# Edge items built between the first feature tiles of a graph attention layer

### What is the reference?

```python
def gat_layer(x, src, dst, W, al, ar, b):
    N = x.shape[0]
    feat = (x @ W).reshape(N, HEADS, HEAD_DIM)
    el = jnp.sum(feat * al[None], axis=-1)
    er = jnp.sum(feat * ar[None], axis=-1)
    e = el[src] + er[dst]
    e = jnp.where(e > 0, e, NEG_SLOPE * e)
    m = jax.ops.segment_max(e, dst, num_segments=N)
    a = jnp.exp(e - m[dst])
    denom = jax.ops.segment_sum(a, dst, num_segments=N)
    alpha = a / denom[dst]
    msg = feat[src] * alpha[:, :, None]
    out = jax.ops.segment_sum(msg, dst, num_segments=N) + b.reshape(1, HEADS, HEAD_DIM)
    return jax.nn.relu(out).reshape(N, HID_DIM)

x = x + gat(layernorm(x), src, dst)    # two gat_layers
x = x + ffn0(layernorm(x))             # experts
x = x + mean_of_neighbours(layernorm(x))
x = x + ffn1(layernorm(x))             # experts
```

### Which lines change?

The load of the first dst of each edge tile goes out first on the ScalarE queue, and the SyncE queue waits for it, then loads the layer's weights and after them the node rows in three parts, each with a semaphore of its own; the statistics of a part wait for that part alone. The item arithmetic that needs the gathered rows (`locals_vector`, `locals_tensor`) moves from before the weights to between the second and the third feature tile, and the storing of the keys (`keys_sync`) to before the second table store. A lane is loaded by one DMA with its neighbours' keys instead of three, one lane per tile from the fourth on. The product has six buffers instead of three, in both layers. The items' buffers now lie where the ring of gathered rows comes later. The word per item goes through the ScalarE queue.

```diff
@@ -113,6 +113,8 @@
     RING, LAG = 12, 6
+    FB = 6
+    HOOK = 2
     SUM_BANKS = (6, 7, 3, 1)
@@ -197,26 +199,6 @@
 
...
     pool_set = sem("constants_pool")
@@ -227,7 +209,8 @@
     pads = sem("pads_set")
-    x_landed = sem("x_landed")
+    firsts_landed = sem("edge_firsts_landed")
+    x_landed = [sem(f"x_landed{i}") for i in range(3)]
     rows_landed = sem("edge_rows_landed")
@@ -250,7 +233,7 @@
         g.memset(spare_flat, 0.0).then_inc(pool_set, 1)
-        g.wait_ge(rows_landed, 16 * 5)
+        g.wait_ge(rows_landed, 16 * 4)
         g.wait_ge(items_ready, EDGE_TILES)
@@ -261,59 +244,66 @@
         n_pad = ET * P - E
+        with nc.allow_non_contiguous_dma(reason="the first dst of each edge tile"):
+            a.dma_start(first_i, dr["dst"][0:(ET - 1) * P + 1:P].unsqueeze(0)).then_inc(firsts_landed, 16)
         a.wait_ge(pads, 5)
...
             a.dma_start(rows[E:ET * P].unsqueeze(0), pad[:, 0:n_pad]).then_inc(rows_landed, 16)
-        with nc.allow_non_contiguous_dma(reason="the first dst of each edge tile"):
-            a.dma_start(first_i, dr["dst"][0:(ET - 1) * P + 1:P].unsqueeze(0)).then_inc(rows_landed, 16)
+        a.wait_ge(items_ready, NODE_TILES)
+        with nc.allow_non_contiguous_dma(reason="one word per item"):
+            a.dma_start(item_tile.rearrange("(c p) -> p c", p=P), node_tile_i).then_inc(item_row_landed, 16)
+        a.wait_ge(item_row_landed, 16)
+        a.dma_start(item_tile_row, item_tile[0:NI].unsqueeze(0)).then_inc(item_row_landed, 16)
 
     def items_sync(q):
-        half = (NT - 1) // 2
-        for a, b in ((0, half), (half, NT - 1)):
+        third = ceil_div(NT - 1, 3)
+        q.wait_ge(firsts_landed, 16)
+        weights_sync(q, 0)
+        for i in range(3):
+            a, b = i * third, min(NT - 1, (i + 1) * third)
             q.dma_start(x[:, a:b, :],
-                        dr["x"][a * P:b * P, :].rearrange("(t p) d -> p t d", p=P)).then_inc(x_landed, 16)
+                        dr["x"][a * P:b * P, :].rearrange("(t p) d -> p t d", p=P)).then_inc(x_landed[i], 16)
         q.wait_ge(pads, 1)
-        q.dma_start(x[0:LAST, NT - 1, :], dr["x"][(NT - 1) * P:N, :]).then_inc(x_landed, 16)
-        weights_sync(q, 0)
-        q.wait_ge(items_ready, NODE_TILES)
-        with nc.allow_non_contiguous_dma(reason="one word per item"):
-            q.dma_start(item_tile.rearrange("(c p) -> p c", p=P), node_tile_i).then_inc(item_row_landed, 16)
-        q.wait_ge(item_row_landed, 16)
-        q.dma_start(item_tile_row, item_tile[0:NI].unsqueeze(0)).then_inc(item_row_landed, 16)
+        q.dma_start(x[0:LAST, NT - 1, :], dr["x"][(NT - 1) * P:N, :]).then_inc(x_landed[2], 16)
+
+    def x_part(v, j):
+        third = ceil_div(NT - 1, 3)
+        if j % third == 0 and j < 3 * third:
+            v.wait_ge(x_landed[j // third], 32 if j // third == 2 else 16)
+
+    def keys_sync(q):
         q.wait_ge(items_ready, KEYS_READY)
...
                         dst_f[0:n, c, :]).then_inc(stream_written, 16)
-        q.wait_ge(pads, 5)
         q.dma_start(key_stream[0:1].unsqueeze(0), pad_lane[:, 0:1]).then_inc(stream_written, 16)
...
                     pad_lane[:, 0:(NC * CI - NI) * P + 1]).then_inc(stream_written, 16)
-        q.wait_ge(items_ready, LOCAL16_READY)
         q.dma_start(local_rows.rearrange("(c p e) -> p c e", c=NIC, p=P), local16).then_inc(local_rows_landed, 16)
...
 
-        for at, first, n in ((1, 1, P), (0, 0, 1), (P + 1, P + 1, 1)):
-            view = key_stream[first:first + NC * CI * P].rearrange("(k i e) -> i k e", k=NC, i=CI)
-            for i in range(CI):
-                with nc.allow_non_contiguous_dma(reason="the keys beside a lane's ends"):
-                    q.dma_start(lane_keys[i * H:(i + 1) * H, :, at:at + n],
-                                view[i:i + 1, :, 0:n].to_broadcast([H, NC, n])).then_inc(lanes_landed, 16)
-                yield
+        q.wait_ge(stream_written, 16 * (NIC + 2))
+        for i in range(CI):
+            keys = bass.AP(key_stream.tensor, i * P, [[0, H], [CI * P, NC], [1, P + 2]])
+            q.dma_start(lane_keys[i * H:(i + 1) * H, :, :], keys).then_inc(lanes_landed, 16)
+            yield
 
...
         p.matmul(bank[0][:, 0:ET], ones[0:1, :], first_f, start=True, stop=True).then_inc(items_psum, 1)
+
+    def locals_tensor(p):
         p.wait_ge(items_ready, LOCAL_READY)
         for c in range(NIC):
-            p.transpose(bank[2][:, c * P:(c + 1) * P], local[:, c, :], ident).then_inc(items_psum, 1)
+            p.transpose(bank[6][:, c * P:(c + 1) * P], local[:, c, :], ident).then_inc(items_psum, 1)
         p.wait_ge(items_ready, SRC_READY)
         for c in range(NIC):
-            p.transpose(bank[3][:, c * P:(c + 1) * P], src_f[:, c, :], ident).then_inc(items_psum, 1)
+            p.transpose(bank[7][:, c * P:(c + 1) * P], src_f[:, c, :], ident).then_inc(items_psum, 1)
 
@@ -325,7 +315,7 @@
         v.tensor_scalar(valid_row, iota_item[:, 0:1], float(LAST), None, ALU.is_lt).then_inc(vec_set, 1)
-        v.wait_ge(rows_landed, 16 * 5)
+        v.wait_ge(firsts_landed, 16)
         vo(v.tensor_scalar(first_i, first_i, 7, None, ALU.arith_shift_right))
@@ -337,14 +327,15 @@
         vo.wait()
...
+    def locals_vector(v):
         v.wait_ge(item_rows_landed, 16 * 2 * NIC)
@@ -362,9 +353,9 @@
         v.wait_ge(items_psum, SRC_PSUM)
-        v.tensor_copy(item_src, bank[3][:, 0:NIC * P]).then_inc(items_ready, 1)
+        v.tensor_copy(item_src, bank[7][:, 0:NIC * P]).then_inc(items_ready, 1)
         v.wait_ge(items_psum, LOCAL_PSUM)
-        v.tensor_copy(item_local, bank[2][:, 0:NIC * P]).then_inc(items_ready, 1)
+        v.tensor_copy(item_local, bank[6][:, 0:NIC * P]).then_inc(items_ready, 1)
 
@@ -379,7 +370,7 @@
         vo(v.tensor_copy(sel_item[:, 1, :], sel_item[:, 0, ::-1]))
-        v.wait_ge(lanes_landed, 16 * 3 * CI)
+        v.wait_ge(lanes_landed, 16 * CI)
         first, last = lane_keys[:, :, 1:P + 1], lane_keys[:, :, P + 1]
@@ -460,7 +451,7 @@
     rows_T = arena.take(2, K * P)
-    feats = arena.take(3, ROW)
+    feats = arena.take(FB, ROW)
     arena.used = max(arena.used, after_work)
@@ -473,8 +464,29 @@
     ring_end = [arena.used, arena.used]
-    arena.used = ring_at + NT * D
-    assert arena.used >= items_end
+
+
+    arena.used = ring_at
+    pad_node, pad_far, pad_key = (arena.take(P, dtype=d)[0:1, :] for d in (I32, I32, F32))
...
+    arena.used = max(arena.used, ring_at + NT * D)
     w_raw = [arena.take(K, D)]
...
@@ -564,7 +576,7 @@
 
-        return 16 * (layer * ceil_div(NT - j % 3, 3) + j // 3 + 1)
+        return 16 * (layer * ceil_div(NT - j % FB, FB) + j // FB + 1)
 
@@ -606,21 +618,21 @@
     def gat_sync(q, layer):
-        if layer == 0:
-            q.wait_ge(items_ready, ITEMS)
-            q.wait_ge(stream_written, 16 * (NIC + 2))
-        lane_loads = lanes_sync(q) if layer == 0 else iter(())
+        lane_loads = iter(())
         for j in range(NT):
+            if layer == 0 and j == HOOK - 1:
+                keys_sync(q)
+                lane_loads = lanes_sync(q)
             n = rows_of(j)
             q.wait_ge(feat_kept, 2 * (layer * NT + j) + 1)
-            q.dma_start(tables[layer][j * P:j * P + n, :], feats[0:n, j % 3, :]).then_inc(table_landed[j % 3], 16)
-            next(lane_loads, None)
-            next(lane_loads, None)
+            q.dma_start(tables[layer][j * P:j * P + n, :], feats[0:n, j % FB, :]).then_inc(table_landed[j % FB], 16)
+            if j > HOOK:
+                next(lane_loads, None)
         for load in lane_loads:
...
         q.wait_ge(local_rows_landed, 16)
-        for j in range(NT - 3, NT):
-            q.wait_ge(table_landed[j % 3], table_value(layer, j))
+        for j in range(NT - FB, NT):
+            q.wait_ge(table_landed[j % FB], table_value(layer, j))
         for s in range(NG):
@@ -638,11 +650,14 @@
             g_.wait_ge(items_ready, ITEMS)
+            g_.wait_ge(stream_written, 16 * (NIC + 2))
+            g_.wait_ge(local_rows_landed, 16)
+            g_.wait_ge(item_row_landed, 32)
         else:
...
             g_.memset(spare_flat, 0.0).then_inc(pool_set, 1)
-        for j in range(NT - 3, NT):
-            g_.wait_ge(table_landed[j % 3], table_value(layer, j))
+        for j in range(NT - FB, NT):
+            g_.wait_ge(table_landed[j % FB], table_value(layer, j))
         for s in range(NG):
...
@@ -713,6 +728,8 @@
         for j in range(NT + 1):
+            if layer == 0 and j == HOOK:
+                locals_tensor(p)
             if j < NT:
@@ -844,6 +861,8 @@
         for j in range(NT + 1):
+            if layer == 0 and j == HOOK:
+                locals_vector(v)
             if layer == 0:
@@ -854,9 +873,9 @@
                 v.wait_ge(feat_psum, layer * NT + i + 1)
-                if i >= 3:
-                    v.wait_ge(table_landed[i % 3], table_value(layer, i - 3))
-                v.tensor_copy(feats[:, i % 3, :], fb[:, 0:ROW]).then_inc(feat_kept, 1)
+                if i >= FB:
```

(42 more changed lines are left out.)

### What did one profiled run look like?

One profiled execution on the slowest core, in us unless ns is written; L12 is line 12 of the kernel. 1 busy time (PEld: TensorE's weight loads), 2 busy tenths in 40 slices (PEclk: granted clock), 3 DMA queues, 4 the chain that ended last, 5 costly groups with the idle time before them and its releaser, 6 DMA issues.

```text
span 3176.5 us, 39840 instructions
## 1 busy us (share of the span) xinstructions
PE 2159.2 (68%) x10661; PEld 1739.0 (55%) x10662; DVE 1768.4 (56%) x4215; ACT 1059.0 (33%) x2852; POOL 1939.4 (61%) x1926
## 2 busy tenths in 40 slices
PE   2477767765877777369999999315555556449970
PEld 1255545544555555268889999314343335449960
DVE  4678987883777777924122222255554445614437
ACT  0287556644566666222233333100000001113320
POOL 1477767724777777777776664437777773025337
PEclk9678887776677777669999999659997777569995
DMA  3455455524555555140311111253333333142224
GB/s 84 119 133 134 125 123 135 136 79 120 130 134 135 133 135 134 28 167 1 107 36 38 38 38 34 72 197 113 103 103 103 104 103 63 49 129 72 71 77 135
DMA packets 221542, 315.34 MB, mean 99 GB/s; under 512 B 73552, under 2 KB 167631, under 8 KB 221039
## 3 DMA queue, kind: packets, MB, share of 16 engines
q0 software_dynamic: 83088, 196.26, 23.6%
q1 hardware_dynamic: 137778, 116.14, 12.4%
q10 hardware_dynamic: 460, 0.40, 0.0%
HBM read 276.75 MB, written 36.29 MB: 99 GB/s over the span
## 4 chain that ended last, share of the span: by engine, by line
PE 32%; POOL 13%; issue 4%; DMA 4%; DVE 4%; SPq 2%; ACT 0%; DVEq 0%; another core or an unknown queue 0%; POOLq 0%; ACTq 0%
PE bank L1635 10%; POOL arena L1989 10%; PE bank L1724 10%; PE bank L1677 3%; POOL arena L1509 3%; PE bank L1692 3%; PE bank L2048 2%; DMA arena<-norm_table,arena 2%; PE bank L1656 1%; PE bank L1610 1%; PE bank L1712 1%; PE bank L2015 1%; PE bank L1601 1%; SPq L1469 1%; SPq L1450 1%
## 5 line engine op out<-in xcount | busy, mean ns | idle before, releaser
L651 POOL DMA_INDIRECT arena<-table,arena x830 | 804.9, 970 | 367.4 <-issue 232.4
L787 PE MATMUL bank<-arena 128*128 128x264 f32 x1660 | 616.7, 520 | 184.6 <-DVE arena L983 118.2
L787 PEld LDWEIGHTS bank<-arena 128*128 128x128 f32 x1660 | 387.1, 252 | 297.3 <-DVE arena L958 85.9
L1989 POOL DMA_INDIRECT arena<-norm_table,arena x415 | 403.2, 972 | 171.1 <-issue 119.4
L1261 POOL DMA_INDIRECT sorted_places<-edge_value,edge_place x391 | 396.6, 1014 | 121.2 <-issue 121.2
L1492 POOL DMA_INDIRECT arena<-token_rows,arena x120 | 165.3, 1377 | 385.7 <-PE bank L1712 229.8
L2048 PE MATMUL bank<-arena 128*128 128x258 f32 x830 | 268.3, 479 | 184.8 <-DMA arena<-norm_table,arena 176.5
L1635 PE MATMUL bank<-arena 128*128 128x128 f32 x2816 | 337.6, 277 | 0.2 <-DVE arena L1923 0.2
L1568 ACT ACTIVATE arena<-bank,arena 128x128 f32<-128x128 f32 x704 | 200.6, 368 | 392.9 <-PE bank L1635 392.9
L983 DVE TENSOR_TENSOR arena<-arena,bank 128x264 f32 x830 | 313.6, 423 | 31.1 <-PE bank L787 26.9
L2048 PEld LDWEIGHTS bank<-arena 128*128 128x128 f32 x830 | 185.3, 234 | 261.1 <-DMA arena<-norm_table,arena 219.4
(11 more groups left out here) (303 smaller groups left out, 2995.7 us busy)
## 6 DMA issues: line engine op xcount, KB each, us to landing
arena<-local_rows SPq DMA_DIRECT2D x206, 128.0 KB
arena<-in_L_ffn_w SPq DMA_DIRECT2D x32, 512.0 KB, 8.2
expert_rows<-arena SPq DMA_DIRECT2D x120, 128.0 KB
arena<-table,arena POOLq DMA_INDIRECT x830
arena<-in_L_ffn_W1p SPq DMA_DIRECT2D x8, 1024.0 KB, 15.8
arena<-in_L_ffn_W2p SPq DMA_DIRECT2D x8, 1024.0 KB, 12.3
arena<-norm_table,arena POOLq DMA_INDIRECT x415
table<-arena SPq DMA_DIRECT2D x48, 132.0 KB, 2.5
```

What stands on the lines that cost most here:

```text
L651: g_.indirect_dma_start(out=ring[:, c % (RING * G), :], out_offset=None, in_=tables[layer], in_offset=bass.IndirectOffsetOnAxis(ap=item_sr ...
L787: p.matmul(bank[SUM_BANKS[i % 4]][:, 0:ROW], sum_hot[:, (g % 3) * G + k, :], ring[:, i % (RING * G), :], start=True, stop=True).then_inc(s ...
L1989: g_.indirect_dma_start(out=g_ring[:, (g % 4) * G + k, 0:D], out_offset=None, in_=norm_table, in_offset=bass.IndirectOffsetOnAxis(ap=s_dst ...
```

### How fast was the old version?

| what | before |
|---|---|
| time, median of 3 runs (lowest to highest) | 3184.04 us (3177.92 to 3184.28) |
| profiled execution: its own time, span | 3177.87 us, 3176.5 us |
| TensorE busy, mean granted clock | 2159.2 us (68%), 0.808 |
| VectorE busy | 1768.4 us (56%) |
| ScalarE busy | 1059.0 us (33%) |
| GpSimd busy | 1939.4 us (61%) |
| 0 to 61 us: TensorE, VectorE, GpSimd busy; granted clock | 4.04, 32.25, 14.81 us; 1.00 |
| 61 to 106 us: TensorE, VectorE, GpSimd busy; granted clock | 35.53, 20.20, 0.00 us; 0.92 |
| 106 to 134 us: TensorE, VectorE, GpSimd busy; granted clock | 4.88, 21.13, 19.08 us; 0.63 |

### What did the forecast say?

VectorE was taken to bound the stretch before the first gather; less waiting and a loop of about 43 us start gathers near 79 us, 32 us earlier, and all behind shifts: 3152 us, range 3139 to 3167 us.

### Did it help?

New time over old: 0.9894, so faster.

The changed kernel takes 3150.34 us (median of 4 runs, 3140.38 to 3150.72) against 3182.47 us (4 runs, 3177.92 to 3184.28) for the kernel before: a ratio of 0.9894 with a 95% interval of 0.9871 to 0.9916. It is 32 us faster, or 1.1%.

What follows compares the result with a forecast made beforehand.

Steps and rivals of the forecast that it cites:

- the first gathers near 79 us: First attention layer: GpSimd's gathers start near 79 us, 5 us from loop to last landing included, 32 us earlier.
- The wait for the firsts: Start of VectorE's work: 10.8 us idle goes, the first load being there when the constants are set at 7.9 us.
- The wait for the gathered item rows: Before the first normed row: 12.7 us idle goes, hidden behind about 14 us of extending weights and taking statistics.
- First normed row near 30 us: VectorE, before the tile loop: 60.4 - 10.8 - 12.7 - 6.8 = 30 us, the last term being moved item arithmetic.
- The loop takes about 43 us: First layer's tile loop: 45 us before; about 10 of 17.5 us store waits go, 6.8 arithmetic and 2 refilling come.
- Six buffers and fewer lane loads do it together: First layer's tile loop: six buffers and 16 lane loads instead of 48 take away about 10 us of store waits.
- The second layer's loop, with six buffers, gives perhaps 1 us: Second attention layer's tile loop: six buffers were to gain perhaps 1 us.
- Everything behind shifts as a block: All work after the first gather moves forward together with the 32 us; the masks still take their time there.
- The strongest way to no gain: First layer's loop: TensorE's clock halves, its 35 us grow by about 30, ending near 3182 us; within 0.2% had 0.06.

### Why was the prediction right?

The main cause of the 32 us is that the stretch before the first gather of the first attention layer became 33.6 us shorter (111.6 to 78.0 us in the profiled executions), and all that follows moved forward with it. VectorE had idled there, and the waits that went account for it: 10.8 us for the first dst of each edge tile, 12.7 us for the gathered item rows and 12.6 of 17.5 us for table stores in the loop, less 2.4 us of a new wait for node rows, make 33.7 us. Forecast were 3152 us, in a range of 3139 to 3167, with the first gathers near 79 us; measured were 3150.34 us and 78.0 us. Undone one at a time in the changed kernel, the three parts cost at the first gather:

| what was put back | first gather, us | later by, us | ratio to the kernel before |
|---|---|---|---|
| nothing (the changed kernel) | 78.0 | | 0.9894 (0.9871 to 0.9916) |
| old order of the first loads | 86.0 | 8.0 | 0.9922 (0.9897 to 0.9947) |
| item arithmetic in front of the weights | 90.0 | 12.0 | 0.9922 (0.9901 to 0.9942) |
| three buffers, and each lane loaded in three pieces (48 loads instead of 16) | 89.5 | 11.5 | 0.9930 (0.9910 to 0.9950) |

The three add up to 31.5 of 33.6 us. The rest fits the 2.44 us wait for node rows, which is gone both with the old order of the loads and with the item arithmetic in front, but it was not measured by itself and is hardly more than the 2 us by which the mark varies where nothing was changed in front of it. The ratios do not rank the three, as their intervals overlap. The statistics in three parts and the new queue for the word per item were not tried by themselves.

Point by point:

- *The wait for the firsts (the first dst of each edge tile), 10.8 us, goes away, as their load goes out alone and ahead of everything.* Right: VectorE used them at 7.86 instead of 18.72 us. Both halves of the reason are needed, which the prediction did not part: with the load first on its queue but weights and node rows started beside it, they were used at 13.7 us, and with it behind the row copies as well at 18.97 us. That the SyncE queue waits for the load is worth 4.1 us at the first gather.
- *The wait for the gathered item rows, 12.7 us, is hidden behind weights and statistics.* Right: the arithmetic on them started at 36.77 us without a wait, and put back in front it waited 13.46 us.
- *First normed row near 30 us.* It came at 32.50 us. The missing term is the wait of 2.44 us for the last third of the node rows, which now start only at 7.9 us behind the firsts and the weights. The prediction had no term for node rows that come late.
- *The loop takes about 43 us, as about 10 of 17.5 us of waits for stores go away and 8.8 us are added.* The mechanism was right, the term too small: 12.6 us of waits went (17.5 to 4.9), and the loop took 40.5 us (32.5 to 73.0). That made up for the late first row; that the sum came out within 2 us owes something to these two misses cancelling.
- *Six buffers and fewer lane loads do it together.* The prediction did not part them. With 48 lane loads six buffers gained nothing at the first gather (89.6 against 89.5 us) and 1.8 us from the first normed row to it; with 16 lane loads they gained 6.7 us (84.7 to 78.0). With six buffers, the fewer loads gained 11.6 us. The loads are the condition: with 48 the issuing queue spent 1.2 us or more on each tile, where a tile takes 1.14 us without waits, and it lagged.
- *The second layer's loop, with six buffers, gives perhaps 1 us.* This did not come. VectorE's waits for stores there went from 2.5 us to nothing, but its waits for TensorE grew from 13.9 to 17.5 us, and from the first kept product to the last the loop took 29.5 us (680.5 to 710.0) against 28.4 before (717.1 to 745.5). Why the waits for TensorE grew was not tried.
- *Everything behind shifts as a block.* Right within 4 us: 33.6 us at the first gather, 34.3 at the last, 37.5 at the end of the profiled executions. The profiled execution of the changed kernel is the fastest of its four; the medians differ by 32 us.
- *The strongest way to no gain, a half clock of TensorE in the loop, brought on by the pause for the item arithmetic,* did not come. The granted clock of the loop was 1.00, the 2.4 GHz level, in spite of the pause; before, the loop had 0.92. The higher clock is not the source of the gain either: in the loop VectorE waited for TensorE 7.2 us before and 8.0 us now.

```profile
DVE arena L859 <- PE bank L738: 7.2, 12, 2.8
...
DVE arena L878 <- PE bank L755: 8.0, 16, 2.8
```

The loop now: stretch, its length, busy us (instructions) of TensorE, weight loads, VectorE, ScalarE and GpSimd, granted clock, DMA share, GB/s:

```profile
36.00:74.00 38.00, 32.07 (x151) 23.21 (x150) 26.05 (x88) 8.96 (x24) 0.00 (x0) 1.00 0.51 140
```

From the first gather to the end the eight profiled executions of this study took between 3057.7 us (three buffers and 48 lane loads) and 3073.8 us (three buffers), without any order by what was undone in front. Where these 16 us come from was not tried; they are why the variants are ranked by the first gather and not by single times.

### What carries over to other kernels?

A wait of an engine that runs in program order is removed by putting ready work between the request and its use; 12.0 us came from moving the item arithmetic behind the weights, the statistics and the first tiles, with no operation changed. Before adding buffers, add up what the queue that drains them must issue for each tile: while that was as long as the tile here, three more buffers gained under 2 us and mostly moved the wait to behind the loop. A small load on which a long chain depends wants the front of its queue and no large transfers beside it on the other queues; here the second half of that was worth 4.1 us.

### What did the runs show of the hardware?

Three loads of a lane, two of them of single words, became one load of the same lane with two more keys, and the packets under 512 B of the whole kernel fell by 6896 (73552 to 66656). The 32 loads that went carried 208 single words each, 6656 in all, so most of the difference is these words. The Trainium skill states this on the page "DMA: Bandwidth & Descriptors", section "Rules for kernel authors": a non-contiguous last dimension becomes one descriptor per element. The count agrees, 6656 words against 6896 packets.

A load of 391 single words (1.5 KB) had landed by 5.10 us, 4.4 us after its issue began, with only the row copies issued behind it. With weights and node rows beside it, VectorE could use it only at 13.7 us, and with it behind the row copies as well near 19 us. The issue of a table store on the SyncE queue took 0.34 us beside loads of single words and up to 1.70 us among loads of whole lanes in the run with six buffers and 48 lane loads, though the store is of the same size. In the changed kernel, with one whole lane to a tile, it took from 0.32 to 1.20 us, and the last six stores went out back to back in 5.46 us.
